# Moving two subtractions between engines in a Flamingo block: low parts of expert weights from GpSimd to VectorE

## Chip, cores and metric

One Trainium2 chip, all 8 cores. Each core computes 4 of the 32 batches with all the weights, and the cores do not talk to each other. The metric is the device time in microseconds of the slowest core, from one execution of the whole program.

## What is computed

Two layers of a gated cross-attention block over x (32 batches of 128 rows of 128). Cut to what matters here:

```python
x = x + tanh(g_xattn[0]) * L0_xattn(layernorm(x), ctx)   # 16 heads of 8, rotary, softmax over 77 context rows
x = x + tanh(g_ffn[0])   * L0_ffn(layernorm(x))          # sigmoid encoder, router top 2 of 8, 8 experts 64->128->64
x = x + tanh(g_xattn[1]) * L1_xattn(layernorm(x), ctx)   # one head
x = x + tanh(g_ffn[1])   * L1_ffn(layernorm(x))          # router top 4 of 8, 8 SwiGLU experts and a shared one
```

## The kernel before

The program is written by engine: each of SyncE (SP), GpSimd (POOL), ScalarE (ACT), VectorE (DVE) and TensorE (PE) has its own block with its instructions in program order, and semaphores (`Signal` objects) between them. Nothing is scheduled by a planner; the written order is the order of each engine.

*First attention.* The work is cut into 16 units (4 batches times 4 quads of heads), `for u in range(UNITS)`. A unit passes through PE (`scores`), DVE (`maximum`, `shift`), PE (`turn`, two units later), ACT (`exps(u)`, lines 683 and 686: the exponential twice, once in float32 as `p32` and once in float16 as `p1`), then a second part `p2 = p32 - p1`, and PE (`weigh`, five units later), which adds the products with p1 and p2. The names of the page carry no buffer numbers: `a_p` is all of p32, p1 and p2. The second parts of units 0 to 12 are taken by POOL (line 595), those of units 13 to 15 by DVE (`second_part`, line 951), as `DRAIN` is 3. ACT's `exps(u)` may write p32 only when the second part of unit u - 2 is done:

```python
act.wait_ge(t_full.sem, u + 1)
if u >= 2:
    act.wait_ge(p2_ready.sem, u - 1)
```

*Output of a batch.* Behind a batch's four units DVE sums the parts (`output_sum`, L958), takes the reciprocal (L962) and divides (`output_divide`, L968); PE turns and projects (L1379, L1386, L1387), with a copy on ACT between (L690); DVE adds it to x (`residual0`, L974). Batches are numbered from 0: the third batch is b = 2 = B - 2.

*Front of the first feed-forward part.* Batches 0 and 1 form group 0. As soon as they are ready, while the last units of the attention still run, DVE takes their moments (L110, L114), POOL the inverse of the deviation (`pool_inverse`: L125, and a pow, L128), DVE scales the rows (`front_rows`, L133), PE turns them (L139), and so on to the router and the 8 experts (`hidden`, L1462).

*Expert weights in two parts.* The big matrices come as 11 pieces by DMA into a ring of 8 slots (`load_piece`). ACT rounds each piece to its high part (`piece_high_`, L694), and the low part `came - high` is taken by POOL (`piece_low_`, L600). `piece_low` counts the low parts, and they are taken in the order of the pieces. Pieces 0 and 1 (128x512 each) are the first weights of the experts of layer 0, piece 2 (128x384) is the rest of that small set, pieces 3 to 10 (128x768 each) belong to layer 1. SP loads piece 8 when `piece_low` is 1, piece 9 when it is 2, piece 10 when it is 3, and behind them w3 (`l_w`):

```python
if i >= RING:
    sp_.wait_ge(piece_low.sem, i - RING + 1)
```

PE waits for `piece_low` = 2 ahead of the first expert (`hidden(0)`). POOL takes the low part of piece 0 behind the second part of unit 6, that of piece 1 behind the second part of unit 9, then, when all units are weighed, clears `l_sel` (L645) and takes piece 2.

Of the kernel before, what the change touches and what calls it, by code (L numbers as in the profile page):

```python
# [39 lines left out]
ALU = mybir.AluOpType  # L40
ACT = mybir.ActivationFunctionType
AX = mybir.AxisListType
F32 = mybir.dt.float32
# [273 lines left out]
def build(nc, x_d, ctxt_d, gates_d, wa_d, rows_d, const_d, ws_d, wf_d, wl_d, sel0_d, sel1_d, w1_d, w2_d, w3_d, out_d):  # L317
    with ExitStack() as ctx:
# [3 lines left out]
        def signal(name, per=1):  # L322
            return Signal(ctx.enter_context(nc.semaphore(name)), per)
# [47 lines left out]
        piece_high = signal("piece_high")  # L371
        piece_low = signal("piece_low")
# [116 lines left out]
        high_of = {"ws": wsh, "w1": w1h, "w2": w2h}  # L489
        low_of = {"ws": wsl, "w1": w1l, "w2": w2l}  # L490
# [20 lines left out]
        def sums():  # L511

            return bank_w[:, T + D:T + D + HEADS * (HD + 1)].rearrange("t (h c) -> t h c", h=HEADS)
# [14 lines left out]
        def piece(tile_of, i):  # L528
            name, a, b, to = PIECES[i]
            return tile_of[name][:, to:to + b - a]  # L530

        def came(i):
            _, a, b, _ = PIECES[i]
            return ring[:, i % RING, 0:b - a]
# [13 lines left out]
        with nc.Block() as block:  # L548
# [41 lines left out]
            def _(pool):  # L590
                def second_part(u):
                    pool.wait_ge(p1_ready.sem, u + 1)
                    if u >= 4:
                        pool.wait_ge(pv_done.sem, u - 3)
                    nc.gpsimd.tensor_tensor(p2[:, u % 4, :], p32[:, u % 2, :], p1[:, u % 4, :], ALU.subtract)\  # L595
                        .then_inc(p2_ready.sem, 1)

                def piece_low_(i):
                    pool.wait_ge(piece_high.sem, i + 1)
                    nc.gpsimd.tensor_tensor(piece(low_of, i), came(i), piece(high_of, i).bitcast(F32), ALU.subtract)\  # L600
                        .then_inc(piece_low.sem, 1)
# [36 lines left out]
                pool.wait_ge(v_third.sem, 1)  # L638
                for u in range(UNITS - DRAIN):
                    second_part(u)  # L640
                    if u in (6, 9):
                        piece_low_((6, 9).index(u))
                f_norm.pool_inverse(nc, pool, 0, exponent)
                pool.wait_ge(pv_done.sem, UNITS)
                nc.gpsimd.memset(sel1[:, :].bitcast(F32), 0.0).then_inc(sel1_zeroed.sem, 1)  # L645
                pool.wait_ge(c_ready.sem, 1)
                piece_low_(2)
                piece_low_(small)
                after_attention0(pool)
# [273 lines left out]
            def _(dve):  # L923
# [30 lines left out]
                def output_sum(b):  # L954

                    dve.wait_ge(pv_done.sem, QUADS * (b + 1))
                    parts = bank_o[b % 2][:, 0:HEADS * VP].rearrange("t (h n c) -> t h c n", h=HEADS, n=3)
                    nc.vector.tensor_reduce(sums(), parts, AX.X, ALU.add).then_inc(o_sum.sem, 1)  # L958

                def output_inverse(b):  # L960
                    dve.wait_ge(o_sum.sem, b + 1)
                    nc.vector.reciprocal(rec[:, b % 2, :], sums()[:, :, HD]).then_inc(o_rec.sem, 1)  # L962

                def output_divide(b):
                    dve.wait_ge(o_rec.sem, b + 1)
                    if b >= 2:
                        dve.wait_ge(on_turned.sem, b - 1)
                    nc.vector.tensor_tensor(on[:, b % 2, :, :], sums()[:, :, 0:HD],  # L968
                                            rec[:, b % 2, :].rearrange("t (h o) -> t h o", o=1)
                                            .to_broadcast([T, HEADS, HD]), ALU.mult).then_inc(on_ready.sem, 1)  # L970

                def residual0(b):
                    dve.wait_ge(w_done.sem, b + 1)
                    nc.vector.scalar_tensor_tensor(out=x[:, b, :], in0=bank_w[:, T:T + D], scalar=tg[:, 0:1],  # L974
                                                   in1=x[:, b, :], op0=ALU.mult, op1=ALU.add).then_inc(x_done.sem, 1)
# [185 lines left out]
                def quad_queries(c, g):  # L1161
# [2 lines left out]
                    nc.vector.tensor_tensor(half(qz[rows, c, :], g), bank_q[g][1][rows, 0:GT], half(qc[rows, :], g), ALU.add)\  # L1164
                        .then_inc(qz_ready.sem, 1)

                def output(b):
                    output_sum(b)
                    output_inverse(b)
                    output_divide(b)  # L1170
# [25 lines left out]
                for u in range(UNITS):  # L1196
                    maximum(u)
                    shift(u)
                    if u < 2:
                        quad_queries(2 + u, 0)  # L1200
                    if u == 0:
                        dve.wait_ge(v_part.sem, 1)
                        nc.vector.tensor_tensor(vr1.rearrange(heads, b=B, h=HEADS),
                                                bank_w[0:S, :].rearrange(heads, b=B, h=HEADS),
                                                vx_parts[:, :, :, 0, 0:HD], ALU.subtract).then_inc(v_rest.sem, 1)
                    if u == 3:
                        rotate_queries(1)
                    if 4 <= u < 4 + QUADS:
                        quad_queries(u - 4, 1)
                    if u in (2 * QUADS, 3 * QUADS):  # L1210
                        output(u // QUADS - 2)
                    if u in (2 * QUADS + 2, 3 * QUADS + 2):
                        if u // QUADS == 2:
                            dve.wait_ge(gate_tanh.sem, 1)
                        residual0(u // QUADS - 2)
                        if u // QUADS == 3:
                            front_norm(0)
                    if u == 2 * QUADS + 1:
                        dve.wait_ge(parts_zeroed.sem, 2)
                        nc.vector.memset(router1.parts[:, :, E1:E1 + 1], 1.0).then_inc(small_ready.sem, 1)  # L1220
                        nc.vector.memset(router1.parts[:, :, 2 * E1 + 1:2 * E1 + 2], 0.0).then_inc(small_ready.sem, 1)
# [4 lines left out]
                second_part(UNITS - 1)  # L1226
                output_inverse(B - 2)
                output_divide(B - 2)
                residual0(B - 2)
                output_sum(B - 1)  # L1230
                output_inverse(B - 1)
# [669 lines left out]
```

## Time and profile before

| what | us |
|---|---|
| median of 3 runs | 143.04 (142.95 to 143.07) |
| the profiled execution's own time | 142.92 |
| its span, slowest core (the others 140.6 to 141.1) | 141.1 |
| PE busy | 131.0 |
| DVE busy | 103.3 |
| ACT busy | 71.8 |
| POOL busy | 54.1 |

The profile is of one execution and shows its slowest core. The span runs from the first to the last instruction; the device time has some time around it. Busy times are sums over the engine's instructions; an idle time in brackets stands ahead of an instruction, with what ended it. All eight cores show a granted TensorE clock of 1.000.

### The profile page before, as it was taken

To read this page: it belongs to the slowest core of one execution; us is meant where nothing else is said; L and a number is where in the kernel's file an instruction comes from. 1 tells how busy PE (TensorE), PEld (TensorE's weight loads), DVE (VectorE), ACT (ScalarE), POOL (GpSimd) and SP (SyncE) were. 2 spreads that over 40 slices of the span, in tenths; PEclk is the share of its full clock that TensorE was granted. 3 is DMA by queue.
4 is the path that set the end of the run, shared out by engine and by line. 5 is a ranking of instruction groups with operands and counts; after the bars stand their busy time and mean duration, and the time that the engine had idled before them with its cause. 6 is when DMAs were issued, how large, how long until landed. Compare 5 with 4: busy or idle time off the path is not lost.

```text
span 141.1 us, 3065 instructions; the slowest of 8 cores (140.6 to 141.1 us)
## 1 busy us (share of the span) xinstructions
PE 131.0 (93%) x1013; PEld 112.5 (80%) x1013; DVE 103.3 (73%) x343; ACT 71.8 (51%) x169; POOL 54.1 (38%) x65
## 2 busy tenths in 40 slices
PE   6986999998898999898999999979999999999992
PEld 2464788887674887545798999979999999999992
DVE  0489999988649761594968798699869757766673
ACT  3053799897666695635854754333333333322330
POOL 8406688989261879722660166300200000000000
DMA  4759995123000198000000000000000010000001
GB/s 121 170 108 285 300 292 208 26 88 116 0 0 0 13 359 217 37 0 2 5 0 0 0 0 0 5 2 2 0 5 0 5 37 0 0 7 0 0 0 37
DMA packets 4929, 8.64 MB, mean 61 GB/s; under 512 B 655, under 2 KB 2704, under 8 KB 4896
## 3 DMA queue, kind: packets, MB, share of 16 engines
q1 hardware_dynamic: 4690, 8.10, 19.9%
q0 software_dynamic: 80, 0.29, 0.8%
q8 instruction: 8, 0.13, 0.4%
q14 instruction: 7, 0.06, 0.2%
q10 hardware_dynamic: 144, 0.07, 0.2%
HBM read 8.19 MB, written 0.26 MB: 60 GB/s over the span
## 4 chain that ended last, share of the span: by engine, by line
PE 65%; POOL 13%; issue 9%; DVE 7%; ACT 4%; DVEq 0%; POOLq 0%; ACTq 0%
PE bank L1635 14%; POOL a_p L595 9%; PE bank L305 8%; PE bank L306 8%; PE bank L307 8%; PE bank L1334 5%; PE bank L1490 4%; POOL l_sel L645 2%; PE bank L1345 2%; PE bank L1474 2%; POOL wsl L600 1%; PE bank L1614 1%; PE bank L1515 1%; PE bank L1462 1%; DVE x L1143 1%
## 5 line engine op out<-in xcount | busy, mean ns | idle before, releaser
L795 ACT ACTIVATE si<-bank 128x256 f32<-128x256 f32 x48 | 18.5, 385 | 32.3 <-PE bank L307 32.3
L1635 PE MATMUL bank<-l_w,gated 128*128 128x128 f32 x192 | 28.6, 274 | 0.0
L1116 DVE TENSOR_TENSOR gated<-bank,si 128x256 f32<-128x256 f32 x48 | 20.2, 420 | 7.2 <-ACT si L795 5.9
L1635 PEld LDWEIGHTS bank<-l_w,gated 128*128 128x128 f32 x192 | 25.1, 190 | 0.0
L305 PE MATMUL bank<-xh,w1l 128*128 128x256 f32 x48 | 17.9, 373 | 0.0
L595 POOL TENSOR_TENSOR a_p<-a_p 77x512 f16<-77x512 f32 x13 | 14.8, 1153 | 2.1 <-ACT a_p L686 1.8
L1334 PE MATMUL bank<-idle 128*128 128x512 bf16 x37 | 12.8, 461 | 1.2 <-DVE idle L1173 1.2
L306 PE MATMUL bank<-xl,w1h 128*128 128x256 f32 x48 | 13.6, 282 | 0.0
L307 PE MATMUL bank<-xh,w1h 128*128 128x256 f32 x48 | 13.5, 281 | 0.0
L307 PE MATMUL bank<-xh,w2h 128*128 128x256 f32 x48 | 13.4, 279 | 0.0
L305 PE MATMUL bank<-xh,w2l 128*128 128x256 f32 x48 | 13.4, 278 | 0.0
L306 PE MATMUL bank<-xl,w2h 128*128 128x256 f32 x48 | 13.4, 278 | 0.0
L1345 PE MATMUL bank<-a_kb,a_qz 128*128 128x308 f32 x32 | 11.7, 452 | 1.3 <-DVE a_qz L1164 1.1
L600 POOL TENSOR_TENSOR w1l<-ring,w1h 128x768 fp32r<-128x768 f32 x4 | 7.3, 1830 | 9.7 <-DVE router_parts L289 7.0
L683 ACT ACTIVATE a_p<-bank 77x512 f32<-77x512 f32 x16 | 9.5, 593 | 2.9 <-PE bank L1356 1.9
L1143 DVE SCALAR_TENSOR_TENSOR x<-bank,l_gx,x 128x128 f32<-128x128 f32 x32 | 9.6, 342 | 0.9 <-PE bank L1635 0.5
L1126 DVE TENSOR_TENSOR gated<-bank,gated 128x256 f32<-128x256 f32 x16 | 6.7, 420 | 4.6 <-PE bank L1614 4.5
L1356 PEld LDWEIGHTS bank<-const,a_ss 128*77 128x77 f32 x64 | 7.9, 146 | 2.7 <-DVE a_ss L943 0.4
L1356 PE MATMUL bank<-const,a_ss 128*77 128x128 f32 x64 | 9.6, 273 | 0.3 <-ACT a_p L686 0.3
L686 ACT ACTIVATE a_p<-bank 77x512 f16<-77x512 f32 x16 | 9.4, 586 | 0.0
L306 PEld LDWEIGHTS bank<-xl,w1h 128*128 128x128 f32 x48 | 9.2, 192 | 0.1
L1490 PE MATMUL bank<-gated,we 128*128 128x256 f32 x32 | 9.3, 384 | 0.0
(214 smaller groups left out, 315.1 us busy)
## 6 DMA issues: line engine op xcount, KB each, us to landing
ring<-in_w SPq DMA_DIRECT2D x8, 384.0 KB, 9.5
l_w<-in_w SPq DMA_DIRECT2D x4, 384.0 KB, 6.7
wf<-in_wf SPq DMA_DIRECT2D x1, 526.5 KB, 4.9
ring<-in_ws SPq DMA_DIRECT2D x2, 256.0 KB, 5.9
we<-in_ws SPq DMA_DIRECT2D x1, 512.0 KB, 7.1
a_wa<-in_wa SPq DMA_DIRECT2D x3, 128.0 KB, 4.1
wl<-in_wl SPq DMA_DIRECT2D x1, 265.0 KB, 6.3
x<-in_x SPq DMA_DIRECT2D x1, 256.0 KB, 3.1
```

Source lines behind the costliest of these rows:

```text
L305: nc.tensor.matmul(out, w_low, m_high, start=start, stop=False)
L306: nc.tensor.matmul(out, w_high, m_low, start=False, stop=False)
L307: return nc.tensor.matmul(out, w_high, m_high, start=False, stop=stop)
L595: nc.gpsimd.tensor_tensor(p2[:, u % 4, :], p32[:, u % 2, :], p1[:, u % 4, :], ALU.subtract)\
L795: nc.scalar.activation(si[:, n % 2, :], bank_h1[n % 2][:, 0:GT], ACT.Silu).then_inc(si_ready.sem, 1)
L1116: nc.vector.tensor_tensor(out, bank_h2[n % 2][:, 0:GT], si[:, n % 2, :], ALU.mult)\
L1143: nc.vector.scalar_tensor_tensor(out=x[:, b, :], in0=sum_at(k, t), scalar=tg[:, 3:4] if e is None else gx[:, g, t, e:e + 1], in1=x[:, b, : ...
L1334: nc.tensor.matmul(bank[:, :], idle[:, 0:128], idle[:, :], start=True, stop=True)
L1345: nc.tensor.matmul(bank_s[u % 2][:, 0:NQ * S].rearrange("t (j s) -> t j s", j=NQ), qz[:, c, b * T:(b + 1) * T], kb[:, :, b, :], start=True ...
L1356: last = nc.tensor.transpose(bank_t[u % 2][0:S, j * T:(j + 1) * T], ss[:, u % 3, j, :], ident)
L1490: nc.tensor.matmul(bank_y[:, 0:GT], we2[:, e * 2 * M0:(e + 1) * 2 * M0], hp[:, n % 3, :], start=False, stop=e == E0 - 1).then_inc(y_made.s ...
L1635: made = nc.tensor.matmul(sum_at(k, t), ag[:, n % 4, t * T:(t + 1) * T], w3[:, c * 128:(c + 1) * 128], start=first and (final or t == 0), ...
```

## The change

VectorE takes the low parts of pieces 0 and 1, one behind the other, behind the divide of the third batch's output and ahead of that batch's residual. POOL no longer takes them, and its low part of piece 2 waits for both.

```diff
                 for u in range(UNITS - DRAIN):
                     second_part(u)
-                    if u in (6, 9):
-                        piece_low_((6, 9).index(u))
                 f_norm.pool_inverse(nc, pool, 0, exponent)
                 pool.wait_ge(pv_done.sem, UNITS)
                 nc.gpsimd.memset(sel1[:, :].bitcast(F32), 0.0).then_inc(sel1_zeroed.sem, 1)
                 pool.wait_ge(c_ready.sem, 1)
+                pool.wait_ge(piece_low.sem, 2)
                 piece_low_(2)
```

```diff
+                def piece_low_by_vector(i):
+                    dve.wait_ge(piece_high.sem, i + 1)
+                    if i:
+                        dve.wait_ge(piece_low.sem, i)
+                    nc.vector.tensor_tensor(piece(low_of, i), came(i), piece(high_of, i).bitcast(F32), ALU.subtract)\
+                        .then_inc(piece_low.sem, 1)
...
                 output_inverse(B - 2)
                 output_divide(B - 2)
+                piece_low_by_vector(0)
+                piece_low_by_vector(1)
                 residual0(B - 2)
                 output_sum(B - 1)
```

On POOL, in the attention's loop and behind it (a_p is a second part, wsl<-ring,wsh a low part of a small piece), there stood before:

```order
L636 TENSOR_TENSOR a_vx<-a_vr,a_vx 77x64x8
L595 TENSOR_TENSOR a_p<-a_p 77x512 x7
L600 TENSOR_TENSOR wsl<-ring,wsh 128x512
L595 TENSOR_TENSOR a_p<-a_p 77x512 x3
L600 TENSOR_TENSOR wsl<-ring,wsh 128x512
L595 TENSOR_TENSOR a_p<-a_p 77x512 x3
L125 TENSOR_SCALAR f_norm_work<-f_norm_mv 128x2
L128 TENSOR_TENSOR f_norm_work<-f_norm_work,exponent 128x2
L645 MEMSET l_sel 128x3072
```

and now:

```order
L636 TENSOR_TENSOR a_vx<-a_vr,a_vx 77x64x8
L595 TENSOR_TENSOR a_p<-a_p 77x512 x13
L125 TENSOR_SCALAR f_norm_work<-f_norm_mv 128x2
L128 TENSOR_TENSOR f_norm_work<-f_norm_work,exponent 128x2
L643 MEMSET l_sel 128x3072
```

The thirteen second parts follow each other with nothing between.

On DVE, from its own second parts to the sum of the last batch, there stood before:

```order
L133 TENSOR_SCALAR f_xn<-x,f_norm_mv,f_norm_work 128x128 x2
L951 TENSOR_TENSOR a_p<-a_p 77x512 x2
L958 TENSOR_REDUCE bank<-bank 128x144
L951 TENSOR_TENSOR a_p<-a_p 77x512
L962 RECIPROCAL a_rec<-bank 128x16
L968 TENSOR_TENSOR a_on<-bank,a_rec 128x128
L974 SCALAR_TENSOR_TENSOR x<-bank,tg,x 128x128
L958 TENSOR_REDUCE bank<-bank 128x144
```

and now:

```order
L133 TENSOR_SCALAR f_xn<-x,f_norm_mv,f_norm_work 128x128 x2
L950 TENSOR_TENSOR a_p<-a_p 77x512 x2
L957 TENSOR_REDUCE bank<-bank 128x144
L950 TENSOR_TENSOR a_p<-a_p 77x512
L961 RECIPROCAL a_rec<-bank 128x16
L967 TENSOR_TENSOR a_on<-bank,a_rec 128x128
L1170 TENSOR_TENSOR wsl<-ring,wsh 128x512 x2
L973 SCALAR_TENSOR_TENSOR x<-bank,tg,x 128x128
L957 TENSOR_REDUCE bank<-bank 128x144
```

The two low parts (L1170) stand between the divide and the residual; the rest keeps its order. PE, ACT and SP keep all their instructions in their order.

## Rows read from the trace of the kernel before

**Rows 1.** The page's first part: busy time of each engine, share, instructions.

```profile
PE 131.0 (93%) x1013; PEld 112.5 (80%) x1013; DVE 103.3 (73%) x343; ACT 71.8 (51%) x169; POOL 54.1 (38%) x65
```

**Rows 2.** Stretches A:B: length, busy of each engine, PEclk, DMA share, GB/s.

```profile
24.00:32.00 8.00, 8.00 (x91) 6.78 (x90) 7.34 (x21) 6.89 (x16) 7.32 (x7) 1.00 0.18 51
32.00:36.00 4.00, 3.49 (x48) 3.08 (x44) 2.74 (x9) 3.14 (x8) 3.70 (x5) 1.00 0.35 102
36.00:40.00 4.00, 3.36 (x39) 2.31 (x35) 3.56 (x8) 2.55 (x6) 0.28 (x1) 1.00 0.00 0
```

**Rows 3.** The chain of waits, 32 to 36.5: start, us, what.

```profile
32.88 0.59 ACT a_p L683
33.48 0.49 ACT a_p L686
...
34.04 1.15 POOL a_p L595
...
35.56 0.72 POOL f_norm_work L128
```

**Rows 4.** POOL's timeline, 25 to 41: start, us, engine, instruction [idle before, releaser].

```profile
25.36 1.27 POOL L600 TENSOR_TENSOR wsl<-ring,wsh 128x512 fp32r<-128x512 f32 x1
...
29.30 1.15 POOL L595 TENSOR_TENSOR a_p<-a_p 77x512 f16<-77x512 f32 x1 [0.44 <-ACT a_p L686]
30.41 1.27 POOL L600 TENSOR_TENSOR wsl<-ring,wsh 128x512 fp32r<-128x512 f32 x1
31.64 3.56 POOL L595 TENSOR_TENSOR a_p<-a_p 77x512 f16<-77x512 f32 x3
...
40.17 2.66 POOL L645 MEMSET l_sel<- 128x3072 f32 x1 [3.89 <-PE bank L1370]
```

**Rows 5.** DVE's timeline, 33 to 42.

```profile
33.87 0.30 DVE L114 BATCH_NORM_AGGREGATE f_norm_mv<-f_norm_stats 128x2 f32<-128x6 f32 x2
...
36.31 0.60 DVE L133 TENSOR_SCALAR f_xn<-x,f_norm_mv,f_norm_work 128x128 f32<-128x128 f32 x2 [1.27 <-POOL f_norm_work L128]
36.83 1.40 DVE L951 TENSOR_TENSOR a_p<-a_p 77x512 f16<-77x512 f32 x2
...
39.66 0.29 DVE L968 TENSOR_TENSOR a_on<-bank,a_rec 128x128 f32<-128x128 f32 x1
41.69 0.35 DVE L974 SCALAR_TENSOR_TENSOR x<-bank,tg,x 128x128 f32<-128x128 f32 x1 [1.73 <-PE bank L1387]
```

**Rows 6.** PE's timeline, 31 to 37.

```profile
31.35 0.60 PE L1356 MATMUL bank<-const,a_ss 128*77 128x128 f32 x4
...
33.40 0.60 PE L1356 MATMUL bank<-const,a_ss 128*77 128x128 f32 x4
...
35.26 0.63 PE L1356 MATMUL bank<-const,a_ss 128*77 128x128 f32 x4 [0.32 <-ACT a_p L686]
35.72 0.35 PE L1370 MATMUL bank<-a_vx,a_p 77*128 77x27 bf16 x8
36.72 0.58 PE L139 MATMUL bank<-const,f_xn 128*128 128x128 f32 x2 [0.64 <-DVE f_xn L133]
```

**Rows 7.** ACT's timeline, 29.8 to 33.

```profile
29.88 0.58 ACT L686 ACTIVATE a_p<-bank 77x512 f16<-77x512 f32 x1
...
32.00 0.27 ACT L690 COPY a_ot<-bank 128x128 f32<-128x128 f32 x1
32.88 0.59 ACT L683 ACTIVATE a_p<-bank 77x512 f32<-77x512 f32 x1 [0.61 <-POOL a_p L595]
```

**Rows 8.** Loads issued from 20 to 60 (KB, median us to landing), and ACT's cast of piece 8.

```profile
ring<-in_w SPq DMA_DIRECT2D x3, 384.0 KB, 3.1
...
59.83 0.84 ACT L694 CAST w2h<-ring 128x768 fp32r<-128x768 f32 x1
```

**Rows 9.** DVE beside POOL at 61.5, and line 227 over the whole span.

```profile
61.48 0.28 DVE L227 TENSOR_TENSOR router_eq<-router_lg 128x128 f32<-128x128 f32 x1
...
61.29 0.69 POOL L128 TENSOR_TENSOR a_norm_work<-a_norm_work,exponent 128x2 f32<-128x2 f32 x1
...
L227 DVE TENSOR_TENSOR router_eq<-router_lg x4: 279/280/282, 43.0 to 106.0; 128x128 f32<-128x128 f32 x4
```

## The prediction

> **What bounds the kernel now.** Times are us from the span's start unless said otherwise. The page's first part shows PE busy for 93% of the span and GpSimd (POOL) for 38% [rows 1]. That says PE sets the end of the long last stage, and nothing on the stretch that the change touches. So the second view is the table by stretches [rows 2]: from 24 to 32 PE is busy all 8.00 of 8.00 us, but from 32 to 36 only 3.49 of 4 and from 36 to 40 3.36 of 4, while POOL fills 3.70 of the 4 us before 36. The granted clock is 1.00 in all of them, the higher of its two levels (2.4 GHz), so no term below comes from the clock. The place to look at is therefore 32 to 40, and the third view, the chain of waits [rows 3], names what holds there: unit 10's second part on POOL (line 595) from 31.64, ACT's two exponentials of unit 12 from 32.88 to 33.97, unit 12's second part on POOL from 34.04 to 35.19, then the inverse of the front norm, whose pow ends at 36.28. The reader should see that POOL and ACT hand over to each other within 0.1 us.
>
> POOL's own timeline shows why it is late there [rows 4]. The low part of piece 0 (1.27 us) begins at 25.36, yet POOL is idle 0.44 us before its instruction at 29.30: that delay has been worked off. The low part of piece 1 begins at 30.41, and behind it stand units 10 to 12 in one row from 31.64, with no idle time ahead. So **piece 0 costs nothing where it is, piece 1 does**.
>
> What hangs on the end of POOL's inverse: DVE's front rows at 36.31, after 1.27 us of idle time that POOL ends, then DVE's own second parts of units 13 and 14 at 36.83 (1.40 for two), the output sum, unit 15, the reciprocal, the divide at 39.66 [rows 5]. PE sits idle for 0.64 before the turn of the front rows at 36.72 [rows 6]. From there to the first expert the engines hand over to one another.
>
> **The change, part by part.**
>
> 1. *Two instructions leave POOL*, 2 x 1.27 = 2.54 less work. Piece 0: 0, by the idle 0.44 behind it. Piece 1: unit 10's operand is ready when ACT's L686 of 29.88 ends, 30.46 [rows 7]; POOL follows such an end by 0.07 (33.97 to 34.04) [rows 3]. Unit 10 then runs 30.53 to 31.68 (1.15) instead of 31.64 to 32.80, and unit 11 right behind it.
> 2. *ACT's exponentials of unit 12* wait for unit 10's second part, now done at 31.68, and for PE's turn, done at 31.35 + 0.60 = 31.95 [rows 6]. What is late next is ACT itself: its copy runs 32.00 to 32.27, and its successor starts some 0.1 before such an end. The idle time by POOL at 32.88 is 0.61 [rows 7]; with the 0.09 of overlap that the idle time has eaten the start moves to 32.18: **0.70 us**. The bound from below is 0.61.
> 3. *Unit 12's second part* waits only for those exponentials: 33.34 to 34.49 instead of 34.04 to 35.19. The inverse then waits for it alone, since the moments that it reads were ready at 33.87 + 0.30 = 34.17 [rows 5]. Its pow ends at 35.58 instead of 36.28.
> 4. *Other limits on that 0.70.* PE's last turn (unit 15, 35.26) waits for unit 13's exponentials, which wait for PE's turn of 33.40 + 0.60 = 34.00 [rows 6]: this does not move. Behind it stands the weighing at 35.72, with a modelled end of 36.07; a successor may start 0.17 before such an end (35.26 + 0.63 = 35.89 against 35.72). So PE can take the front turn between 35.90 and 36.07, and it is wanted at 36.72 - 0.70 = 36.02. **The cap on the gain is between 0.65 and 0.82**; the gain is taken as 0.70. DVE has been idle since 36.31 - 1.27 = 35.04, in time for front rows at 35.61.
> 5. *Two instructions come to DVE*, between the divide and the residual of the third batch. There DVE is idle 1.73 until PE's projection ends; the residual starts at 41.69 [rows 5]. Both sides move by 0.70, so the hole stays; a successor that overlaps the divide by 0.08 has 1.81 of it. No row shows this shape on DVE. The nearest has as many elements a partition (512), both inputs in SBUF and a wait for the one before it: the two second parts, 1.40 for the pair, on 77 partitions [rows 5]. The bound from above is POOL's price for the very instruction, 1.27, so 2.54 for the pair [rows 4]; the bound from below is 2 x 0.29 = 0.58, the divide's price for 128 elements. I take the nearest row: **1.40, hidden, with 0.41 to spare**; if the cover were gone, 1.40 would lie on the path. At the upper bound the pair overruns by 2.54 - 1.81 = 0.73.
> 6. *Queues and waits.* The wait of the second low part for the first is inside the 1.40. Behind both stand the residual, the last batch's sum and the front logits on DVE, and on PE whoever waits for these. PE's first expert wants both low parts only behind the router's gates, which come after the last batch's output; it now has them at about 40.6, before POOL's clearing of l_sel (40.17 to 42.83, now 0.70 earlier) has ended. POOL's new wait stands behind that clearing and is met. On SP the loads of pieces 8 and 9 wait for these two low parts: they go out at about 39.9 and 40.6 instead of behind POOL's ends at 26.63 and 31.68. Three such loads landed after a median of 3.1, and ACT casts piece 8 at 59.83 and piece 9 later [rows 8]. Piece 10 and the loads of w3 behind it wait for piece 2, as before, and move with the rest. Cost 0, covered by 15 us.
> 7. *Downstream.* From 40 on the waits that I find are for another engine's work and none is for a transfer, so the 0.70 should be carried to the end. Bounds of what arrives: 0 and 0.82.
>
> **Sum** against the profiled execution, 142.92 (span 141.1 and 1.8 around it): -0.70 + 0 + 0 = 142.22. The median of the three runs shown is 143.04, 0.12 above it, which gives 142.34. I say **142.3**.
>
> **A rule that speaks against the change.** DVE beside POOL: DVE's L227 at 61.48, both inputs in SBUF, lies inside POOL's pow of 61.29 to 61.98 and took 0.28; the four instructions of that line took 279 to 282 ns, the first of them at 43.0, with POOL idle [rows 9]. The Trainium skill, SBUF — State Buffer, section "SBUF: two separate sides", says that a DVE instruction with two SBUF inputs and a GpSimd instruction that reads SBUF exclude each other for a whole instruction. By that rule L227 would have begun at 61.98, which this trace does not show, though on short instructions only. Its wider form, against any GpSimd instruction, is R3 below.
>
> **Rivals.**
>
> - *R1, the pair is dear.* POOL's price on DVE, 2.54: an overrun of 0.73 against a gain of 0.70, so 143.1. For it: no row of this shape on DVE. Against: the second parts' 0.70 each.
> - *R2, the gain is not freed or is taken back.* PE's order holds the front turn where it is, or a later stage absorbs the gain: 143.0. For it: the cap starts at 0.65, and PE is full until 32. Against: PE's idle 0.64 before the front turn, ended by DVE.
> - *R3, slower: POOL shuts DVE out.* POOL's clearing of l_sel takes 2.66 and starts behind the last weighing, 40.17 now and 39.47 then [rows 4]. DVE's first low part would run 39.17 to 39.87, so the clearing is ready before the second. If they exclude each other, the clearing runs 39.87 to 42.53 and the second low part 42.53 to 43.23; the residual follows at 43.3 instead of 41.69, 1.6 later, and 143.04 + 1.6 = 144.6. It decides as soon as the second low part ends after 41.69. Against it: the residual of 41.69 ran inside the clearing and took 0.35, though one of its inputs is in PSUM. [...]
>
> **Chances.** Forecast 0.78; R1 0.06; R2 0.09; R3 0.07. A measurement of this kernel tells 0.2% (0.29 us) from no change. The forecast is a gain of 0.5%; R1 and R2 fall within 0.2%; R3 lies above. So faster 0.78, within 0.2% 0.15, slower 0.07. The range runs from the cap (143.04 - 0.82 = 142.2, and 0.1 for scatter: 142.1) to R1, 143.1. The forecast's own range is 142.1 to 142.6.
>
> **What would show it.** In the profile after: POOL's thirteen second parts without a break after 30.5, the last from about 33.3; ACT's exponentials of unit 12 at 32.2 with no idle time by POOL; front rows at 35.6; two DVE rows of 128x512 with about 0.70 each from 39.2; the residual of the third batch at 41.0, still ended by PE; every later row 0.70 earlier. Wrong would be: a low part of over 0.9 on DVE, a residual that PE does not release, a clearing of l_sel that takes over 2.7 or starts after 39.6, or idle time on PE after 46 that was not there.

## The result, and the profile after

The changed kernel took 142.43 us (median of 5 runs, 142.32 to 142.54) against 143.04 (5 runs, 142.83 to 143.07). The ratio is 0.996 with a 95% interval of 0.9946 to 0.9975: faster by 0.6 us, 0.4%. The profiled execution took 142.32, with a span of 140.5 on its slowest core. In some executions, whatever the kernel, the cores of one die or of both show a lower granted clock and the time is longer (156.82 in one of those with piece 1 alone moved); the medians below take in every execution, the ratios leave these out.

Absolute times of the two traces need one correction. Cores start at different moments: unit 0's second part began at 15.93 on the core shown of before and begins at 16.01 on the core shown of after, so 0.08 is to be taken off every row of after. The first row is of before, the second of after:

```profile
15.93 1.15 POOL L595 TENSOR_TENSOR a_p<-a_p 77x512 f16<-77x512 f32 x1
16.01 1.16 POOL L595 TENSOR_TENSOR a_p<-a_p 77x512 f16<-77x512 f32 x1
```

Counted from that instruction to the third batch's residual, all eight cores need 25.75 to 25.77 before and 25.04 to 25.05 after: **0.71 to 0.72 less on every core**. To the last additions to x (DVE's row of four that closes the program) it is 121.84 to 121.91 before and 121.12 to 121.22 after, so the whole of it reaches the end.

POOL's timeline after; the columns are those of [rows 4]:

```profile
24.32 1.15 POOL L595 TENSOR_TENSOR a_p<-a_p 77x512 f16<-77x512 f32 x1 [0.33 <-ACT a_p L685]
26.32 1.15 POOL L595 TENSOR_TENSOR a_p<-a_p 77x512 f16<-77x512 f32 x1 [0.86 <-ACT a_p L685]
...
29.37 3.65 POOL L595 TENSOR_TENSOR a_p<-a_p 77x512 f16<-77x512 f32 x3 [0.54 <-ACT a_p L685]
33.41 1.15 POOL L595 TENSOR_TENSOR a_p<-a_p 77x512 f16<-77x512 f32 x1 [0.39 <-ACT a_p L685]
...
34.92 0.72 POOL L128 TENSOR_TENSOR f_norm_work<-f_norm_work,exponent 128x2 f32<-128x2 f32 x1
39.53 2.66 POOL L643 MEMSET l_sel<- 128x3072 f32 x1 [3.89 <-PE bank L1378]
```

POOL now waits for ACT ahead of each of units 6 to 9. Units 9 to 11 stand in one row from 29.37, and the last part, unit 12's, waits 0.39 for ACT's exponentials. The pow begins at 34.92, that is 34.84 in the time of before, where it was 35.56 [rows 3].

ACT's timeline around unit 12:

```profile
32.08 0.27 ACT L689 COPY a_ot<-bank 128x128 f32<-128x128 f32 x1
32.24 0.61 ACT L682 ACTIVATE a_p<-bank 77x512 f32<-77x512 f32 x1
...
34.11 0.59 ACT L682 ACTIVATE a_p<-bank 77x512 f32<-77x512 f32 x1 [0.78 <-PE bank L1364]
```

The idle 0.61 that POOL ended [rows 7] is gone; ACT's next idle time, 0.78 ahead of unit 13's exponentials, is ended by PE's turn.

DVE's timeline, and PE's at the front turn:

```profile
35.68 0.60 DVE L133 TENSOR_SCALAR f_xn<-x,f_norm_mv,f_norm_work 128x128 f32<-128x128 f32 x2 [0.56 <-POOL f_norm_work L128]
36.20 1.40 DVE L950 TENSOR_TENSOR a_p<-a_p 77x512 f16<-77x512 f32 x2
...
39.24 1.48 DVE L1170 TENSOR_TENSOR wsl<-ring,wsh 128x512 fp32r<-128x512 f32 x2
41.05 0.35 DVE L973 SCALAR_TENSOR_TENSOR x<-bank,tg,x 128x128 f32<-128x128 f32 x1 [0.34 <-PE bank L1395]
```

```profile
35.80 0.35 PE L1378 MATMUL bank<-a_vx,a_p 77*128 77x27 bf16 x8
36.08 0.59 PE L139 MATMUL bank<-const,f_xn 128*128 128x128 f32 x2
```

The pair costs 1.48 and lies in the hole; 0.34 of the hole is left, still ended by PE. The front turn shows no idle time in brackets any more: it starts 0.40 behind the front rows (0.41 before, [rows 5] and [rows 6]), and by now also within 0.1 of the end of PE's weighing (35.80 + 0.35 = 36.15). The clearing of l_sel at 39.53 ran beside the pair and took its 2.66.

### The profile page after: what moved, and what is told of

The parts are those of the page before. It is cut to its first block, busy times and chain, and to the rows that moved or that the text cites. A ratio compares the mean times of both kernels' runs of the same rounds, so it can differ in the third digit from the quotient of the medians.

```text
span 140.5 us, 3066 instructions; the slowest of 8 cores (139.9 to 140.5 us)
## 1 busy us (share of the span) xinstructions
PE 131.0 (93%) x1013; PEld 112.5 (80%) x1013; DVE 104.6 (74%) x345; ACT 71.6 (51%) x169; POOL 51.8 (37%) x63
## 4 chain that ended last, share of the span: by engine, by line
PE 74%; DVE 12%; issue 5%; ACT 4%; POOL 2%; DVEq 0%; POOLq 0%; ACTq 0%
PE bank L1643 14%; PE bank L305 8%; PE bank L306 8%; PE bank L307 8%; PE bank L1342 5%; PE bank L1353 5%; PE bank L1498 5%; PE bank L1364 3%; DVE a_ss L942 2%; DVE a_mx L936 2%; PE bank L1482 2%; PE bank L139 1%; PE bank L1622 1%; PE bank L1523 1%; PE bank L1470 1%
```

## The experiments

Times are medians of the runs of one kernel; each ratio is against runs of the kernel before on the same chip.

### Only piece 1 moved

```diff
+                    if u == 6:
+                        piece_low_(0)
...
-                piece_low_by_vector(0)
                 piece_low_by_vector(1)
```

> The changed kernel with piece 0's low part back on GpSimd behind unit 6; only piece 1 goes to VectorE. My account (piece 0 was free on GpSimd, piece 1 carried the whole cost): the gain stays, 142.4 us, within 0.1 of the change, GpSimd idle only some 0.4 ahead of unit 9, unit 12's exponentials 0.70 earlier. Rival (the two parts share the gain): 142.7, half of it.

142.22 against 143.00, ratio 0.9953 (0.9940 to 0.9965). From unit 0's second part to the residual every core needs 25.05 to 25.06, what the whole change gives. GpSimd's timeline shows where piece 0's low part goes:

```profile
25.28 1.27 POOL L600 TENSOR_TENSOR wsl<-ring,wsh 128x512 fp32r<-128x512 f32 x1
26.51 2.28 POOL L595 TENSOR_TENSOR a_p<-a_p 77x512 f16<-77x512 f32 x2
29.21 3.65 POOL L595 TENSOR_TENSOR a_p<-a_p 77x512 f16<-77x512 f32 x3 [0.42 <-ACT a_p L687]
```

Its delay is worked off before unit 9 (idle 0.42). Moving piece 1 alone gives the whole gain.

### Piece 0 shrunk in the kernel before

```diff
-                    if u in (6, 9):
-                        piece_low_((6, 9).index(u))
+                    if u == 6:
...
+                        nc.gpsimd.tensor_tensor(piece(low_of, 0)[:, 0:1], came(0)[:, 0:1],
+                                                piece(high_of, 0).bitcast(F32)[:, 0:1], ALU.subtract)\
+                            .then_inc(piece_low.sem, 1)
+                    if u == 9:
+                        piece_low_(1)
```

> The kernel before, but GpSimd's low part of piece 0 computes one column only, and a clearing of that tile stands early in GpSimd's idle time; 511 columns of piece 0's low part are left at zero. Piece 1 stays on GpSimd behind unit 9. My account (piece 0 was free): like the kernel before, 143.0, within 0.1; GpSimd idle 0.9 behind unit 6 instead of 0. Rival (less work on GpSimd in the loop pays, whichever it is): 142.4 to 142.7.

143.04 against 143.05, ratio 1.0001 (0.9993 to 1.0010). GpSimd's instruction fell from 1.27 to 0.19, and ahead of the next one GpSimd is now idle for 0.72:

```profile
25.44 0.19 POOL L646 TENSOR_TENSOR wsl<-ring,wsh 128x1 fp32r<-128x1 f32 x1
26.35 1.16 POOL L596 TENSOR_TENSOR a_p<-a_p 77x512 f16<-77x512 f32 x1 [0.72 <-ACT a_p L694]
```

This is the other half of the same statement: 1.08 us less work on GpSimd at a place where it catches up is worth nothing.

### Both low parts on GpSimd, later

```diff
                 f_norm.pool_inverse(nc, pool, 0, exponent)
+                piece_low_(0)
+                piece_low_(1)
```

with none on VectorE.

> Both low parts stay on GpSimd, but behind the inverse of the front norm, in its idle 3.9 us; VectorE takes none. My account (what counts is that they leave the place between the second parts): 142.4 us like the change; two low parts at 35.6 to 38.1, the clearing of l_sel at 39.5 as in the change. Rival (two-input instructions of VectorE and GpSimd exclude each other): VectorE's three second parts at 36.2 to 38.8 lie beside them and would be pushed back by 1.2 or more, 143.4 or later.

146.58 against 143.00, ratio 1.0249 (1.0235 to 1.0262): 3.6 us slower; the rival account had the direction, but not the instructions that were held. On core 7, whose clock stayed at 1.00, the timelines of GpSimd and VectorE read:

```profile
35.25 2.48 POOL L600 TENSOR_TENSOR wsl<-ring,wsh 128x512 fp32r<-128x512 f32 x2
```

```profile
35.30 2.52 DVE L133 TENSOR_SCALAR f_xn<-x,f_norm_mv,f_norm_work 128x128 f32<-128x128 f32 x2 [0.56 <-POOL f_norm_work L128]
37.73 1.40 DVE L951 TENSOR_TENSOR a_p<-a_p 77x512 f16<-77x512 f32 x2
```

The two front rows took 2.52 instead of 0.60 [rows 5]. Taken one by one they lasted 1.29 and 1.30, and each ended 0.09 behind the end of one of GpSimd's low parts: PE turned the first at 36.65 and the second at 37.87. It was these that were shut out, not the second parts, which followed with their usual 1.40. That makes the residual 1.94 later than in the change on that core (26.98 from unit 0's second part, against 25.04).

The rest of the loss is the clock. PE had 0.33 of work between 36 and 38 on core 0, and its table by stretches shows the granted clock go to 0.50, the lower of the two levels (1.2 GHz), behind that:

```profile
36.00:38.00 2.00, 0.33 (x1) 0.14 (x1) 2.00 (x3) 0.00 (x0) 1.94 (x2) 1.00 0.15 11
38.00:40.00 2.00, 1.92 (x15) 1.38 (x16) 1.95 (x5) 1.35 (x3) 0.00 (x0) 0.88 0.82 224
40.00:42.00 2.00, 2.00 (x13) 1.09 (x13) 1.03 (x3) 0.84 (x2) 0.00 (x0) 0.50 0.52 154
42.00:44.00 2.00, 2.00 (x18) 1.83 (x17) 0.00 (x0) 0.49 (x2) 1.54 (x1) 0.77 0.01 5
```

On core 0 the residual came after 28.39, 1.41 later than on core 7; seven of eight cores lost time in this way, six of them 1.1 to 1.5 and core 5 (29.52) 2.5. Core 7 had the same gaps on PE and kept its clock, so the gaps alone do not decide it.

### GpSimd's low parts beside the second parts

```diff
                 f_norm.pool_inverse(nc, pool, 0, exponent)
+                pool.wait_ge(f_norm.rows.sem, f_norm.rows.upto(0))
+                piece_low_(0)
+                piece_low_(1)
```

with none on VectorE.

> Both low parts on GpSimd behind the inverse as in the run that lost 3.6 us, but held until VectorE's front rows are done, so that they lie beside VectorE's own second parts (two SBUF inputs) and not beside the front rows (one tensor from SBUF to SBUF and two scalars a partition). If only the front rows' form is shut out by GpSimd: second parts keep 0.70, GpSimd's pair 2.5 from 36.0, time 142.4. If two-input instructions are shut out too, as the rule on the shared pair says: the second parts wait for the ends of the low parts, 1.0 to 1.8 later, idle PE, perhaps a fall of the granted clock again: 143.5 to 146.5. I hold the second for likelier now (0.6).

143.89 against 143.05, ratio 1.0055 (1.0037 to 1.0073). GpSimd's and VectorE's timelines:

```profile
36.28 3.33 POOL L600 TENSOR_TENSOR wsl<-ring,wsh 128x512 fp32r<-128x512 f32 x2 [0.72 <-DVE f_xn L133]
```

```profile
36.12 2.36 DVE L952 TENSOR_TENSOR a_p<-a_p 77x512 f16<-77x512 f32 x2
38.40 0.60 DVE L959 TENSOR_REDUCE bank<-bank 128x144 f32<-128x432 f32 x1
38.92 1.23 DVE L952 TENSOR_TENSOR a_p<-a_p 77x512 f16<-77x512 f32 x1
```

Both sides are longer: 2.36 instead of 1.40 and 1.23 instead of 0.69 on VectorE, 3.33 instead of 2.48 on GpSimd. Taken one by one, the instructions took turns: VectorE's first part ended at 36.80, GpSimd's first low part (1.65 long) at 37.93, VectorE's second part (1.65) at 38.48, GpSimd's second low part (1.72) at 39.62, VectorE's third part (1.23) at 40.15. Each of GpSimd's ended 1.13 or 1.14 behind the end of VectorE's before it, each of VectorE's 0.53 or 0.55 behind GpSimd's, which is what waiting looks like. Sharing would have made all of them longer, yet VectorE's first part kept its 0.68 with GpSimd's low part beside it from 36.28. The reduce between them, which reads PSUM, kept its 0.60. The residual came 1.42 later than in the change (26.46 from unit 0's second part on the core shown).

### A clearing beside the front rows

```diff
                 f_norm.pool_inverse(nc, pool, 0, exponent)
+                nc.gpsimd.memset(scratch[:, :], 0.0)
```

> The changed kernel with an extra clearing of a scratch tile (128x2048, some 1.8 us) on GpSimd right behind the inverse, beside VectorE's front rows; it reads nothing from SBUF and nobody waits for it. If GpSimd's writes shut the front rows out too: the rows take 1.8 to 2.0 instead of 0.60, time 143.7 or later. If only reads do: rows 0.60, 142.4.

145.18 against 143.05, ratio 1.0155 (1.0140 to 1.0170). On core 3, with its clock at 1.00:

```profile
35.55 1.88 DVE L133 TENSOR_SCALAR f_xn<-x,f_norm_mv,f_norm_work 128x128 f32<-128x128 f32 x2 [0.56 <-POOL f_norm_work L128]
```

```profile
35.48 1.79 POOL L643 MEMSET scratch<- 128x2048 f32 x1
```

A GpSimd instruction that only writes shuts these rows out as well: 1.88 instead of 0.60. Here the first row lasted 1.81 and ended 0.09 behind the clearing, the second took its usual 0.34. Behind the gap on PE the clock fell on four cores, which lost 1.2 to 1.5 more; in the other four executions three to six cores show it, and the rest kept theirs.

### The clearing of l_sel away from the pair

```diff
                 pool.wait_ge(pv_done.sem, UNITS)
+                pool.wait_ge(x_done.sem, B - 1)
                 nc.gpsimd.memset(sel1[:, :].bitcast(F32), 0.0)
```

> The changed kernel with GpSimd's clearing of l_sel held back until the third residual is done, so that it runs beside no low part. If the two exclude or slow each other, the pair on VectorE falls from 1.48 to 1.40 or less; if not (my account: 1.48 is the price on 128 partitions) it stays 1.48. Time 142.4 either way, since the clearing would end at about 43.9, ahead of piece 2 at 45.6.

142.48 against 143.00, ratio 0.9965 (0.9952 to 0.9978). The clearing ran at 41.68, and the pair kept its 1.48:

```profile
39.40 1.48 DVE L1171 TENSOR_TENSOR wsl<-ring,wsh 128x512 fp32r<-128x512 f32 x2
```

So the clearing neither shuts out nor slows the low parts, which have two SBUF inputs, though a clearing does hold the front rows. The 0.08 above the forecast price is not its doing.

### A third low part on VectorE

```diff
+                    else:
+                        nc.vector.tensor_tensor(piece(low_of, i), came(i), piece(high_of, i).bitcast(F32), ALU.subtract)\
+                            .then_inc(again.sem, 1)
+                        dve.wait_ge(again.sem, 1)
```

so that piece 0's low part is taken twice.

> The changed kernel with piece 0's low part computed twice on VectorE (an extra 128x512 of about 0.74 us in the hole ahead of the third residual). My account: the hole has 0.34 left, so 0.4 goes to the path: 142.8 us, the residual released by VectorE's own queue and 0.4 later. Rival (the hole is wider than read, or the residual is not on the path): 142.4. Rival (all of it is paid): 143.1.

142.59 against 143.00, ratio 0.9972 (0.9961 to 0.9982), 0.1 above the run with the clearing moved and 0.4 above that with piece 1 alone. The trace says it more sharply than the medians:

```profile
39.17 0.68 DVE L1172 TENSOR_TENSOR wsl<-ring,wsh 128x512 fp32r<-128x512 f32 x1
39.88 1.49 DVE L1175 TENSOR_TENSOR wsl<-ring,wsh 128x512 fp32r<-128x512 f32 x2
41.29 0.34 DVE L974 SCALAR_TENSOR_TENSOR x<-bank,tg,x 128x128 f32<-128x128 f32 x1
```

From the first low part to the residual it is 2.12 instead of 1.81, and no idle time stands ahead of the residual: VectorE's queue releases it. The low part of piece 2, behind the router, comes 0.30 later too (6.70 after the first low part, against 6.40). The hole ends where it was read, and 0.31 of an instruction of some 0.7 is paid, not the 0.4 expected.

### Piece 2 on VectorE too

```diff
-                piece_low_by_vector(0)
                 piece_low_by_vector(1)
+                piece_low_by_vector(2)
```

with piece 0 back on GpSimd behind unit 6, and piece 2 taken off GpSimd.

> Piece 0 stays on GpSimd behind unit 6 (free there), pieces 1 and 2 (128x512 and 128x384) go to VectorE in the hole ahead of the third residual, 0.74 + 0.6 of 1.81. GpSimd's low part of piece 2 (1.01 from 45.6, for which PE waited 0.3 in the kernel before) is gone. My account: 0.2 to 0.3 below the change, 142.1 to 142.2. Rival (PE's wait only moves, the experts' stage is bound by the hand-over of ACT and VectorE): 142.4.

142.36 against 143.05, ratio 0.9955 (0.9941 to 0.9968): no better than piece 1 alone. The two cost 1.34 in the hole, and the 0.3 us that PE waited for GpSimd's low part ahead of the experts' bias products is gone. But PE's first product with an expert's output (first row, of the changed kernel; second row, of this run) hardly moves:

```profile
47.40 0.59 PE L1498 MATMUL bank<-gated,we 128*128 128x256 f32 x2
47.23 0.60 PE L1499 MATMUL bank<-gated,we 128*128 128x256 f32 x2
```

It starts 31.36 after unit 0's second part, where the change needs 31.39. PE now waits 0.2 for VectorE's gated product; the rival account holds.

### ScalarE's cast moved, with and without the change

```diff
-                    if u in (5, 8, 11):
-                        piece_high_((5, 8, 11).index(u))
+                    if u in (5, 8, 12):
+                        piece_high_((5, 8, 12).index(u))
```

> Piece 0 on GpSimd behind unit 6, piece 1 on VectorE, and besides ScalarE's cast of piece 2 (0.51 us, ahead of the second batch's copy, for which PE then waits 0.19) goes behind unit 12's exponentials, where ScalarE is idle 0.78. My account (the new limits are PE's projection, which waits for that copy, and the turn of unit 13 behind it): everything from 32 on 0.2 to 0.3 earlier than with piece 1 moved alone, 142.0. Rival (the front turn is held by something else on PE): 142.2.

142.34 against 143.07, ratio 0.9948 (0.9933 to 0.9962). This is the kernel with piece 1 alone moved, plus the cast. From unit 0's second part to the residual all cores need 24.96 to 24.97, 0.07 to 0.09 less than the change, not 0.2 to 0.3. ScalarE's timeline says why:

```profile
31.96 0.26 ACT L691 COPY a_ot<-bank 128x128 f32<-128x128 f32 x1
32.44 0.59 ACT L684 ACTIVATE a_p<-bank 77x512 f32<-77x512 f32 x1 [0.23 <-PE bank L1365]
```

The copy is 0.39 earlier (15.68 after unit 0's second part, against 16.07), but unit 12's exponentials now wait for PE's turn and start 0.07 earlier. The turn of unit 12 was that close behind. The rival account, that something else on PE holds the front turn, does not hold either. PE's timeline at the front turn:

```profile
35.72 0.36 PE L1379 MATMUL bank<-a_vx,a_p 77*128 77x27 bf16 x8
36.28 0.58 PE L139 MATMUL bank<-const,f_xn 128*128 128x128 f32 x2 [0.20 <-DVE f_xn L133]
```

The weighing comes 0.35 earlier than in the change (19.44 after unit 0's second part, against 19.79), the front turn only 0.07 (20.00 against 20.07): it waits for the front rows, not for PE.

For the second run, the cast moved in the kernel before:

> The kernel before with ScalarE's cast of piece 2 moved alone, both low parts still on GpSimd between the second parts. My account (GpSimd holds unit 12's exponentials until 32.8 there, so an earlier copy gives nothing): 143.0 within 0.1. Rival (the copy is on the path by itself): 142.8.

144.60 against 143.07, ratio 1.0106 (1.0092 to 1.0121): slower by 1.5. Two things add up. On all cores unit 12's exponentials start 0.4 behind the end of unit 10's second part instead of 0.08:

```profile
31.34 2.27 POOL L595 TENSOR_TENSOR a_p<-a_p 77x512 f16<-77x512 f32 x2
```

```profile
32.91 0.59 ACT L683 ACTIVATE a_p<-bank 77x512 f32<-77x512 f32 x1 [1.34 <-POOL a_p L595]
```

Unit 10's part ends at 31.34 + 1.15 = 32.49, the exponentials start at 32.91. With that the residual comes 0.3 later (26.07 after unit 0's second part on core 0, against 25.76). Why ScalarE needs 0.42 here is not settled; what differs is that it had been idle for 1.34 and not for 0.61. And on cores 2 and 4 the granted clock fell. Core 4's stretches:

```profile
34.00:36.00 2.00, 1.32 (x17) 1.26 (x18) 0.45 (x1) 2.00 (x5) 1.77 (x3) 1.00 0.06 18
36.00:38.00 2.00, 1.37 (x13) 0.80 (x12) 1.63 (x4) 0.94 (x3) 0.30 (x1) 0.78 0.00 0
38.00:40.00 2.00, 2.00 (x14) 1.58 (x13) 1.86 (x5) 0.80 (x2) 0.00 (x0) 0.50 0.00 0
40.00:42.00 2.00, 2.00 (x23) 1.47 (x22) 0.07 (x1) 1.03 (x3) 0.32 (x1) 0.87 0.00 0
```

There the residual came 27.5 after unit 0's second part. PE had several short gaps instead of one (0.59, 0.55 and 0.41 ahead of the last two turns and the front turn), but core 0 had the same ones and kept its clock. The slowest core sets the time, so one such core is enough.

## Why the prediction was right, and where it was not

*Piece 0 free, piece 1 the whole cost:* shown from both sides, by moving piece 1 alone (25.05 to 25.06, the change's own figure) and by shrinking piece 0 alone (ratio 1.0001).

*ACT's exponentials 0.70 earlier:* 32.24 less 0.08 against 32.88 is 0.72. The middle of the chain was read right: the idle 0.61 with the overlap that it had eaten.

*The cap between 0.65 and 0.82:* it did not bind. In the change the front turn starts both 0.40 behind the front rows and about where the weighing ends, so that trace alone does not tell which holds it; with the cast moved the weighing was 0.35 earlier and the turn still followed the rows by 0.41. What ended the gain was step 2, ScalarE's copy ahead of unit 12's exponentials, and 0.07 behind it PE's turn of unit 12. The prediction had that turn 0.23 ahead (31.95 against 32.18). In the run with the cast moved the exponentials start 0.14 behind the turn's modelled end (31.70 + 0.60 = 32.30, and 32.44), while those of unit 11 start 0.04 behind theirs (30.35 + 0.60 = 30.95, and 30.99); where the 0.14 comes from is not settled.

*The pair hidden:* 1.48, not 1.40. Each low part lasts 0.68 to 0.69 on 128 partitions, as the second parts do on 77, but the second one starts 0.78 behind the first, where the second parts start 0.72 apart. The cover was 1.81 and 0.34 of idle time is left, where the prediction said 0.41. The third low part showed that the hole ends there.

*The sum:* 0.72 in the traces against the 0.70 forecast, 0.61 in the medians (142.43, forecast 142.3). Medians scatter by more than that difference: with piece 1 alone moved the traces show 0.71 and the medians 0.78.

*A sign that did not come:* the prediction expected GpSimd's second parts without a break after 30.5. There is a break of 0.39 ahead of unit 12's, and the prediction's own third step implies one, as unit 11 ends some 0.5 before the 33.34 at which unit 12 was to start. The start itself was right: 33.41, which is 33.33 in the time of before.

*The step that missed* is the reading of DVE beside POOL. The prediction took one short row, L227 inside POOL's pow, as a sign that the two do not exclude each other, and held a chance of 0.07 for exclusion at the clearing. Its outcome for the change stands: the clearing does not shut the low parts out (1.48 beside it and 1.48 away from it). But the row did not carry what was read into it. Longer instructions show exclusion in three of four pairings: low parts on GpSimd against two-input second parts (2.36 for 1.40, and 3.33 for 2.48 on the other side), low parts against front rows (2.52 for 0.60), and a clearing against front rows (1.88 for 0.60). The trace of before held a row of this kind too, just ahead of the one that was read: GpSimd's L125 at 60.86, beside DVE's L989 (60.73 to 61.15, both inputs in SBUF), took 0.35 and ended 0.06 behind it, where the other seven instructions of that line and shape took 0.18 or 0.19. All eight cores show this.

The Trainium skill, SBUF — State Buffer, section "Who interferes with whom", has this pattern: a DVE instruction with two SBUF inputs contends with a GpSimd instruction that reads SBUF and not with one that only writes it, and `tensor_scalar` can enter a 2-port mode, in which DVE contends with GpSimd. The four pairings agree with it; that the front rows ran in such a mode is taken from their being held, as no row names the mode. The same section has the loser blocked for the whole instruction. L227 inside the pow does not agree with that, and why it was let through is not settled.

What this means for the change is that POOL's idle 3.9 us behind the inverse, the natural place for the two low parts, is the wrong one.

*The clock:* the prediction took no term from it, since the clock was 1.00 in the stretches that it read, and the changed kernel's is 0.998 to 1.000. Three of the experiments lengthened PE's gaps, and there the cores whose clock fell lost 1.1 to 1.5 us more, one of them 2.5, beside 0.3 to 1.9 for the wait itself.

## What to carry to other kernels

When work sits in the queue of a helper engine between hand-overs, look for the next idle time behind it on that engine: if there is one, the work is free where it is. If a row without idle time leads from it to the next join, it is paid as far as the next other limit lies behind: here 0.72 us of piece 1's 1.27, as ScalarE's own queue took over. Before filling GpSimd's idle time, look at what VectorE does in it; here an idle engine with 3.9 us free was the worst place tried, and a hole of 1.8 us on the busier engine the right one. Measure from a common instruction on each core, not from the span's start, when a gain is of the size of the cores' scatter.

## What the runs showed of the hardware that was not expected

- VectorE's `tensor_scalar` from SBUF to SBUF (128x128 float32) waited for a whole GpSimd instruction, reading or only writing, and ended 0.09 behind it: 1.88 and 2.52 for two that take 0.60 alone.
- Subtractions with two SBUF inputs each, on both engines at once, took turns: 2.36 and 3.33 for pairs that take 1.40 and 2.48.
- A gap on PE of 0.9 us twice (the low parts beside the front rows) or 1.39 once (the clearing beside them) was followed by the granted clock at 0.50 on seven and on four of eight cores; the residual came 1.1 to 1.5 later there, on one core 2.5. The other cores had the same gaps and stayed at 1.00.
- A ScalarE instruction started 0.08 behind the end of the GpSimd instruction that it waited for after 0.61 us of idle time, and 0.42 behind it after 1.34 us. This stays open.
